# Routing preludes of the sixteen-expert layers begun one group sooner, and a later combine transpose in the eight-expert layers

### What is the reference?

```python
x = x + 0.5 * L0_ffn(layernorm(x))   # 8 experts, top 2, gelu, hidden 512     (F0a)
x = x +       L0_attn(layernorm(x))  # 16 heads, causal                       (A0)
x = x + 0.5 * L0_ffn(layernorm(x))   #                                        (F0b)
x = x + 0.5 * L1_ffn(layernorm(x))   # 16 experts, top 8, and a shared one    (F1a)
x = x +       L1_attn(layernorm(x))  # one head of 128                        (A1)
x = x + 0.5 * L1_ffn(layernorm(x))   #                                        (F1b)

def L1_ffn(x):
    scores  = sigmoid(x @ gate_w.T)
    inds    = top_k(scores + expert_bias, 8)
    combine = 2.826 * scores[inds] / sum(scores[inds])     # one weight per token and expert
    y  = sum_e combine[e] * (silu(x @ w_gate[e].T) * (x @ w_up[e].T)) @ w_down[e].T
    return y + shared expert of the same form, without a weight
```

### What was edited?

In the sixteen-expert layers the layer norm of groups 2 and 3 (15 steps on DVE) is put into the last five experts of the group two before, so that it is done when the group before begins; the other steps of PE, ACT and DVE stand at other expert numbers, by group. The down product runs four experts behind the up product and not three, with six buffers for it and not five. In the eight-expert layers PE's last prelude step, the transpose of the combine weights, comes behind the eighth expert and not behind the seventh. The loops over groups 1 and 2 are unrolled.

```diff
-            hs_hi = sb("hs_hi", [P, 5, GW], F32R, s)
-            hs_lo = sb("hs_lo", [P, 5, GW], F32R, s)
-            sb("moe1_free0", [P, 2 * GW], F32, s)
+            hs_hi = sb("hs_hi", [P, 6, GW], F32R, s)
+            hs_lo = sb("hs_lo", [P, 6, GW], F32R, s)
...
+        PE_STEPS = ({6: 1, 8: 1, 10: 1, 13: 1}, {0: 1, 3: 1, 6: 1, 10: 1}, {0: 1, 3: 1, 6: 1, 10: 1}, {6: 1, 8: 1, 10: 1, 13: 1})
+        ACT_STEPS = ({7: 1, 9: 1, 11: 1}, {1: 1, 4: 1, 7: 1}, {1: 1, 4: 1, 7: 1}, {7: 1, 9: 1, 11: 1})
+        EARLY_DVE = {0: (2, 2, 1), 1: (2, 2, 1), 2: (1, 1, 1), 3: (1, 1, 0), 7: (0, 0, 1), 11: (0, 2, 2), 12: (2, 2, 1), 14: (0, 0, 1)}
+        NEXT_DVE = {12: (1, 1, 1), 13: (1, 1, 1), 14: (1, 1, 1), 15: (1, 1, 1), 16: (1, 1, 1)}
+        LATE_DVE = {1: (0, 0, 1), 7: (0, 1, 2), 8: (1, 1, 1), 9: (1, 1, 1), 11: (0, 0, 1)}
+        DVE_STEPS = (EARLY_DVE, LATE_DVE, LATE_DVE, EARLY_DVE)
...
         def f0_pe(pe, g, u, n, first, split, prelude, weights=None):
...
-                if e in (2, 3, 4, 6):
+                if e in (2, 3, 4, 7):
                     go_on(prelude)
...
-        DOWN_LAG = 3
-        SLOTS = 5
+        DOWN_LAG = 4
+        SLOTS = 6
...
         def f1_pe(pe, g, v, n, first, split, prelude):
...
-                if e in (5, 7, 8, 11):
-                    go_on(prelude)
+                go_on(prelude, PE_STEPS[g].get(e, 0))
...
-        def f1_act(act, v, first, prelude):
+        def f1_act(act, g, v, first, prelude):
             for e in range(E1S):
-                if e in (6, 8, 9):
-                    go_on(prelude)
+                go_on(prelude, ACT_STEPS[g].get(e, 0))
...
-        def f1_dve(dve, g, v, first, prelude):
+        def f1_dve(dve, g, v, first, prelude, following):
             for e in range(E1S):
...
-                steps = {0: (1, 1, 1), 1: (1, 1, 1), 2: (1, 1, 1), 3: (1, 1, 1), 4: (1, 1, 1), 6: (0, 0, 1), 10: (2, 2, 2), 11: (2, 1, 0), 12: (0, 1, 0)}.get(e, (0, 0, 0))
+                steps = DVE_STEPS[g].get(e, (0, 0, 0))
+                coming = NEXT_DVE.get(e, (0, 0, 0)) if g < GROUPS - 2 else (0, 0, 0)
                 go_on(prelude, steps[0])
+                go_on(following, coming[0])
...
                 go_on(prelude, steps[1])
+                go_on(following, coming[1])
...
                 go_on(prelude, steps[2])
+                go_on(following, coming[2])
...
         def _(dve):
...
-                    with dve.Fori(1, GROUPS - 1) as g:
-                        main(dve, g, u + g, False, prelude_dve(dve, n + g + 1, r + g + 1, g + 1, k, *loaded))
+                    preludes = [prelude_dve(dve, n + g + 1, r + g + 1, g + 1, k, *loaded) for g in range(GROUPS - 1)]
                     following = next_dve(dve, name, n + 4, r + 4, xs)
-                    main(dve, 3, u + 3, False, following)
+                    preludes.append(following)
+                    for g in range(GROUPS):
+                        if k:
+                            main(dve, g, u + g, g == 0, preludes[g], preludes[min(g + 1, GROUPS - 1)])
...
         def _(pe):
...
-                    with pe.Fori(1, GROUPS - 1) as g:
+                    for g in range(1, GROUPS - 1):
                         main(pe, g, u + g, n + g, False, False, prelude_pe(pe, n + g + 1, r + g + 1, g + 1, k))
```

More of the change, by code:

```diff
@@ L715, in f0_pe_finish, with f0_act @@
             f0_pe_back(pe, u)
-        def f0_act(act, u, first, prelude, weights=None):
+        def f0_act(act, g, u, first, prelude, weights=None):
             for e in range(E0):
@@ L1872, in _ @@
                     f1_pool(pool, u, name == "F1a")
-                    with pool.Fori(u + 1, u + GROUPS) as v:
+                    for v in range(u + 1, u + GROUPS):
                         f1_pool(pool, v, False)
@@ L1892, in _ @@
                         whole(prelude_act(act, n, r, 0, k))
[L1893 to L1896, removed]
+                    main(act, 0, u, True, prelude_act(act, n + 1, r + 1, 1, k), *((a0_act_weights(act),) if name in a0_along else ()))
+                    for g in range(1, GROUPS - 1):
+                        main(act, g, u + g, False, prelude_act(act, n + g + 1, r + g + 1, g + 1, k))
+                    main(act, 3, u + 3, False, next_act(act, name, n + 4, r + 4))
                 if kind == "F1":
@@ L1922, in _ @@
                         whole(prelude_dve(dve, n, r, 0, k, *loaded) if n else opening)
-                    main(dve, 0, u, True, prelude_dve(dve, n + 1, r + 1, 1, k, *loaded), *((a0_dve_weights(dve),) if name in a0_along else ()))
-                    with dve.Fori(1, GROUPS - 1) as g:
-                        main(dve, g, u + g, False, prelude_dve(dve, n + g + 1, r + g + 1, g + 1, k, *loaded))
+                    preludes = [prelude_dve(dve, n + g + 1, r + g + 1, g + 1, k, *loaded) for g in range(GROUPS - 1)]
                     following = next_dve(dve, name, n + 4, r + 4, xs)
-                    main(dve, 3, u + 3, False, following)
+                    preludes.append(following)
+                    for g in range(GROUPS):
+                        if k:
+                            main(dve, g, u + g, g == 0, preludes[g], preludes[min(g + 1, GROUPS - 1)])
+                        else:
+                            main(dve, g, u + g, g == 0, preludes[g], *((a0_dve_weights(dve),) if g == 0 and name in a0_along else ()))
                     finish(dve, u + 3, 3, following)
```

### What did one profiled run look like?

The page is one execution under the profiler, slowest core; times in us unless marked ns, Lnnn a source line. Parts: engine busy times, 40 slices in busy tenths (PEclk is TensorE's granted clock), DMA queues, the critical chain, the costliest instruction groups (busy, mean ns, idle before and its releaser), DMA issues.

```text
span 1588.1 us, 22827 instructions
## 1 busy us (share of the span) xinstructions
PE 1429.9 (90%) x7100; PEld 1016.9 (64%) x7100; DVE 1148.6 (72%) x2685; ACT 956.1 (60%) x1645; POOL 412.8 (26%) x536
## 2 busy tenths in 40 slices
PE   4899995999999999999989999788897799879887
PEld 3677784555555555555467777566675688757666
DVE  5567776987777777776247778877878677777765
ACT  3578882156767667667768888545543455445454
POOL 6100002343153252231000005644442000034444
PEclk9999998799999999999989999989998899999999
DMA  6211110000000000000013111222221000022222
GB/s 176 55 41 41 40 41 0 1 1 1 1 1 1 1 1 1 1 1 1 1 40 135 41 40 54 81 81 77 84 102 52 28 20 13 28 80 87 101 80 80
DMA packets 23935, 67.87 MB, mean 43 GB/s; under 512 B 2592, under 2 KB 13088, under 8 KB 19552
## 3 DMA queue, kind: packets, MB, share of 16 engines
q1 hardware_dynamic: 23120, 66.67, 12.0%
q10 hardware_dynamic: 720, 0.04, 0.0%
HBM read 65.26 MB, written 1.44 MB: 42 GB/s over the span
## 4 chain that ended last, share of the span: by engine, by line
PE 65%; DVE 18%; ACT 7%; issue 7%; POOL 2%; DVEq 0%; DMA 0%; ACTq 0%; POOLq 0%
PE ps L460 12%; PE ps L461 11%; PE ps L462 11%; PE ps L1178 9%; PE ps L1196 8%; PE ps L1159 8%; DVE hs L939 3%; ACT hs_hi L883 2%; DVE xn L436 1%; DVE hs_lo L915 1%; PE ps L1589 1%; DVE nt L422 1%; ACT prob L1281 1%; DVE ps L1306 1%; PE ps L536 1%
## 5 line engine op out<-in xcount | busy, mean ns | idle before, releaser
L1281 ACT ACTIVATE prob<-ps 128x512 f32<-128x512 f32 (+3 forms) x640 | 299.7, 539 | 130.9 <-PE ps L1196 128.3
L1309 DVE TENSOR_REDUCE mx<-ps 128x1 f32<-128x384 f32 (+2 forms) x384 | 220.1, 602 | 64.2 <-PE ps L1178 63.6
L1178 PE MATMUL ps<-kT_m,qT_m 128*128 128x512 f32 (+3 forms) x640 | 219.4, 423 | 6.0 <-DVE mx L1306 2.2
L727 ACT ACTIVATE h<-ps,b1T 128x512 f32<-128x512 f32 x256 | 165.8, 682 | 75.0 <-PE ps L462 66.4
L1178 PEld LDWEIGHTS ps<-kT_m,qT_m 128*128 128x128 f32 x640 | 116.2, 197 | 127.8 <-DVE mx L1309 58.6
L738 DVE TENSOR_TENSOR h_lo<-h,h_hi 128x1024 fp32r<-128x1024 f32 x128 | 158.5, 1240 | 46.7 <-ACT h_hi L732 46.5
L915 DVE TENSOR_TENSOR hs_lo<-hs,hs_hi 128x512 fp32r<-128x512 f32 x136 | 122.5, 901 | 87.0 <-ACT hs_hi L883 86.3
L1306 DVE CUSTOM_DVE_ANT_0 ps<-ps,maskw 128x512 f32<-128x512 f32 (+3 forms) x256 | 156.0, 625 | 36.4 <-PE ps L1178 36.0
L837 POOL TENSOR_TENSOR sgw<-sg,cwb1a 128x512 f32<-128x512 f32 x64 | 87.6, 1372 | 301.4 <-ACT sg L901 299.5
L1159 PE MATMUL ps<-prob,vq 128*32 128x512 f32 (+3 forms) x1280 | 150.1, 541 | 1.4 <-POOL prob L1370 1.1
L883 ACT ACTIVATE hs_hi<-hs 128x512 fp32r<-128x512 f32 x136 | 85.7, 630 | 100.6 <-DVE hs L939 94.5
(11 more groups left out here) (232 smaller groups left out, 2937.7 us busy)
## 6 DMA issues: line engine op xcount, KB each, us to landing
cwb<-cwd SPq DMA_DIRECT2D x32, 512.0 KB, 3.6
cwb1a<-cwd SPq DMA_DIRECT2D x16, 1024.0 KB, 4.6
cwb1b<-cwd SPq DMA_DIRECT2D x16, 1024.0 KB, 4.6
wraw<-in_W SPq DMA_DIRECT2D x16, 256.0 KB, 3.4
m1raw<-in_m SPq DMA_DIRECT2D x1, 3264.0 KB, 11.9
tabq<-in_rope SPq DMA_DIRECT2D x8, 256.0 KB, 3.2
tabk<-in_rope SPq DMA_DIRECT2D x4, 512.0 KB, 4.2
a0raw<-in_a0down SPq DMA_DIRECT2D x1, 1536.0 KB, 13.4
```

Source lines behind the costliest of these rows:

```text
L727: nc.scalar.activation(h[:, c, :], ps[:, c, :], ACT.Gelu, bias=b1T[:, e * CH + c:e * CH + c + 1]).then_inc(h_done, 1)
L1178: nc.tensor.matmul(o, qT_m[:, g % 2, hd, t * P:(t + 1) * P], kT_m[:, k0:k1], start=True, stop=True).then_inc(mx_ps, 1)
L1281: nc.scalar.activation(prob[:, (u % 2) * 4 + hd, jd * P:], ps[:, 4 + i % 3, jd * P:], ACT.Exp, scale=SCALE0).then_inc(exp0_done, 1)
L1309: nc.vector.tensor_reduce(out=mx0[:, g % 2, t, hd, c:c + 1], in_=ps[:, bank, 0:w], axis=AX.X, op=ALU.max).then_inc(mx_done, 1)
```

### How fast was the old version?

| what | value |
|---|---|
| time, median of 3 runs | 1592.49 us (1588.22 to 1593.21) |
| profiled execution, its own time | 1589.78 us |
| span of the profile | 1588.1 us |
| PE busy | 1429.9 us (90%) |
| DVE busy | 1148.6 us (72%) |
| ACT busy | 956.1 us (60%) |
| POOL busy | 412.8 us (26%) |
| mean granted TensorE clock | 0.955 |
| chain that ended last | PE 65%, DVE 18%, ACT 7%, issue 7% |

### Did it help?

Change in run time: -0.5%.

| what | before | after |
|---|---|---|
| time, median | 1590.81 us (9 runs, 1586.54 to 1593.21) | 1582.67 us (9 runs, 1579.53 to 1585.59) |
| ratio, 95% interval | | 0.995 (0.9939 to 0.9961) |
| profiled execution, its own time | 1589.78 us | 1583.94 us |
| span of the profile | 1588.1 us | 1581.8 us |
| PE / DVE busy | 1429.9 / 1148.6 us | 1430.7 / 1146.5 us |

The kernel is faster, by 8 us and not by 40.

A forecast was written before the change was run, and what follows sets the result against it. PE should bound the sixteen-expert layers but stops for the next group's routing prelude. Gains of 28, 15 and 5 us make 48, less 8 given back: net 40, so 1552 us, range 1530 to 1576 us.

The forecast's parts named there:

- PE's stops for the combine weights: Sixteen-expert layers, waits before the combine transposes: about 28 of 35.4 us back, middle groups wholly, group 0 and hand-over in part.
- The stops for xn and xT_lo: PE's waits for the normalised x (15.9 us) and the low part of its transpose (11.5 us): about 15 us back.
- The layers of eight: Eight-expert layers, PE's waits for combine weights: about 5 of 10.3 us back, as DVE holds the eighth expert's work behind the copy.
- Given back at the fuller ends of groups: Ends of groups 0 and 1: 15 more DVE steps in each of four groups, about 2 us each, 8 us lost.
- That DVE can carry layer norm beside a full PE: Sixteen-expert layers: DVE takes the layer norm without stopping PE, if not asked at once; PE 10, DVE 8.54 of 10 us.
- The rival that DVE alone sets a group's length: DVE, busy 7.80 of 10 us where PE starves, limits a group: no gain, about 1597 us; chance of slower 0.05.

### Why was the prediction wrong?

The forecast was 1552 us, 40 us less; the kernel went from 1590.81 to 1582.67 us, 8 us less. The direction was right, the size was not. The main cause: PE still stops for the combine weights of the next group (cwpad), 31.6 us in all where 35.4 stood and some 28 were to go, because it asks for them before DVE has made them. With PE's transpose of them, and DVE's copy of its output, put two experts later in groups 1 and 2 the kernel takes 1565.47 us, about 15 us less (a ratio to the kernel before of 0.9853, against 0.995 for the change). That is about half of the 32 us that the forecast had too many; the rest is spread over the points below, and not all of it is told apart.

How the 8 us add up depends on the order in which the edits are made. With PE's later transpose of the combine weights in the layers of eight alone the ratio is 0.9988, 1.9 us, with 1 inside the interval, which can't be told from nothing. Unrolling all loops on top of that, with the sixteen-expert layers in their old order, brings it to 1.0055, 10.6 us back. The new order on top of both brings it to 0.995, 16.7 us won. These parts are not independent. In the unrolled old order 15 layer-norm instructions in the first three experts of the four middle groups last 1.0 to 1.3 us; in the changed kernel no layer norm stands there. So a part of the 16.7 us is the new order doing away with what unrolling brought, and what the loops still cost the changed kernel no run shows. Against the kernel before, in the profiles, the middle groups are about 5 us shorter together and the two groups 0 are 4.2 us longer.

- **PE's stops for the combine weights: 28 of 35.4 us were to come back, each of PE's steps was to find its input made.** This is the step that failed. The stops after the change are 31.6 us, 3.8 less. In the four middle groups they fell from 21.7 to 17.7 us; in the two groups 0, which were to win a part, they rose from 10.8 to 13.9 us; one of 2.9 us, at the hand-over from the layers of eight, is gone, as it is with the later transpose in those layers alone (32.5 us). The forecast took it that an input made behind expert 9 is there for a step behind expert 10. PE's up product waits only for the hs of three experts before. So at the moment it asked, 1087.57 us, DVE had not begun hs of expert 8 (1088.22 us), and cwpad came at 1090.86 us. With the transpose put two experts later the stops of the middle groups vanish.
- **What makes DVE late was not in the forecast.** Two table loads of 1.28 us on ACT stand around the routing's exp; hs of the expert behind comes 5.5 us after the one before it, where about 2 us is usual. With a function that needs no load in its place, so that the weights are others, it comes after 2.7 us, and the kernel takes 1556.37 us, about 26 us less than the change. A small routing instruction on DVE, 1.28 us long with the loads and 0.18 us without, makes about 1.1 us of that difference; the loads and this instruction were not tried apart. On the cost of a switch the Trainium skill (ScalarE: Activation LUTs, What ACT_TABLE_LOAD costs) gives about 2.66 us with the drain. Here two switches and the exp between them take 1081.45 - 1078.62 = 2.83 us together, far from twice that figure, and the measurement decides.
- **The stops for xn and xT_lo: 15 of 27.4 us.** They came to 19.7 us, 7.7 less, and stops for hs, 5.5 us, are new. Four of the five stops for xn, 1.2 to 1.5 us each, open the middle groups, where PE's lead explains them: xn is ready behind the last expert on DVE, and PE asks behind the first of the next group. Two stops of 2.5 us for xT_lo and 5.3 of the 5.5 us for hs stand in the two groups 0, into which more of DVE's steps were packed; why they come there was not tried.
- **The layers of eight: 5 of 10.3 us.** The stops for cwpad fell by 5.4 us as forecast, but waiting for h_lo rose by 6.2 us, 4.7 of it in the last group before the sixteen-expert layers. That DVE would be held there was named; that this gives back as much was not.
- **Given back at the fuller ends of groups, 8 us.** Not shown, and too large for group 0: against the old order in the same unrolled code it is 1.3 us longer in the first sixteen-expert layer and 2.9 us in the second, 4.2 us together, and its stops for cwpad grew there by 2.7 us (from 11.2 to 13.9). What the fuller end of group 1 costs can't be told from what it wins.
- **Unrolling was left out.** It was read as no change of work. With the old order and the loops unrolled the middle groups take 50.9 to 51.2 us where they took 48.0 to 49.4, and the kernel 1597.98 us. POOL's loop alone, unrolled, brings about 6 us of the 10.6. A small DVE instruction that starts together with POOL's product, 0.01 to 0.04 us behind it, either passes in 0.16 us or lasts till that product ends, 1.26 us, and then holds the next hs; in the kernels with the old order and a loop left the 9 middle groups where it passes take 48.0 to 49.4 us, the 7 where it is held 50.3 to 51.2 us. The Trainium skill (SBUF — State Buffer, Who interferes with whom) states that a DVE instruction with two inputs in SBUF contends with a GpSimd instruction that reads SBUF, that the port pair they share is an exclusive lock, and that issue order decides which of the two blocks; the trace agrees, as the held one, with two inputs in SBUF, ends with POOL's product.
- **That DVE can carry layer norm beside a full PE** was read from one stretch with PE busy all of 10 us, and one stretch doesn't show it for others. The same steps at the same places in unrolled code went with groups 2 to 3 us longer.

The rival that DVE alone sets a group's length, with no gain, falls for the middle groups: 15 us came back by moving one step on PE and the copy that takes its output, with the same DVE work. For group 0 it had a point: there PE's stops for cwpad grew by 3.1 us against the kernel before, and the stops at the hs products came, as it said.

### What carries over to other kernels?

When a step of one engine is put among the work of another, count the room from how far the asking engine may run ahead, not from the step numbers. Here PE may begin an expert's up product when hs of three experts before is made; a step one expert behind its producer's stopped PE for 4.1 to 5.5 us, one three experts behind did not, and two was not tried. A long wait in the trace has a place, where it is asked, and a lateness, what the producer waited for; a change to either may win, and the sum of the waits is not what a small shift of place returns. An edit that changes no work, as unrolling a loop, can still move two engines against each other; it is best timed apart from the rest.

### What was not expected of the hardware?

- A 128x4 instruction on DVE took 0.16 us or 1.26 us, though it started 0.03 us behind POOL's product on 128x512 in both cases, and the group around it took 48 to 49 us or 50 to 51 us with it; hs, a product with one input in PSUM, kept to 0.63 to 0.69 us in all 136 records after the change.
- Unrolling POOL's loop alone, no change of work, lengthened three of the four middle groups from 48 to 51 us; the fourth was long before it.
- After an idle PE of 4.2 us the granted clock averaged 0.64 over the next 4.8 us and was full again in the stretch after.
